# Counting the next places of a sort on in PSUM, and spreading the rows that padding reads

**Profile.** The page is one execution under the profiler, slowest core; times in us unless marked ns, Lnnn a source line. Parts: engine busy times, 40 slices in busy tenths (PEclk is TensorE's granted clock), DMA queues, the critical chain, the costliest instruction groups (busy, mean ns, idle before and its releaser), DMA issues. The chain is left out here.

```text
span 5481.6 us, 84513 instructions
## 1 busy us (share of the span) xinstructions
PE 3436.3 (63%) x18854; PEld 2395.6 (44%) x18855; DVE 2979.6 (54%) x7781; ACT 2242.8 (41%) x6113; POOL 2626.3 (48%) x2634
## 2 busy tenths in 40 slices
PE   6745666666656888888888885661175555455542
PEld 2312222222223666666666664551165445445542
DVE  7975555555655333333333337971198555455547
ACT  1405555555654444444444448971197000000002
POOL 3775444444553555555555550077600544545542
PEclk8957777778877888888888887885587777777766
DMA  5322222122221666656666575463443221222213
GB/s 166 110 88 67 60 65 63 59 61 65 61 68 56 191 190 186 195 186 188 188 191 188 184 173 222 169 241 114 130 194 87 58 49 47 53 53 53 56 41 39
DMA packets 314711, 638.06 MB, mean 116 GB/s; under 512 B 54382, under 2 KB 188567, under 8 KB 306551
## 3 DMA queue, kind: packets, MB, share of 16 engines
q0 software_dynamic: 99440, 246.85, 16.9%
q1 hardware_dynamic: 172984, 266.76, 15.7%
q10 hardware_dynamic: 42192, 123.38, 6.1%
HBM read 424.53 MB, written 212.24 MB: 116 GB/s over the span
## 5 line engine op out<-in xcount | busy, mean ns | idle before, releaser
L367 POOL DMA_INDIRECT rec_d<-arena x830 | 887.8, 1070 | 815.8 <-issue 520.7
L853 POOL DMA_INDIRECT arena<-b_tab,arena x880 | 839.2, 954 | 730.4 <-DVE arena L874 405.8
L767 PE MATMUL psum<-arena 128*128 128x440 f16 x3360 | 776.5, 390 | 369.5 <-DVE arena L626 140.8
L626 DVE TENSOR_SCALAR arena<-iota_t,arena 128x880 f16<-128x880 f16 x840 | 516.1, 664 | 545.9 <-remote 320.5
L461 ACT ACTIVATE arena<-arena 128x128 f16<-128x128 f16 x1680 | 568.5, 388 | 469.9 <-remote 333.1
L767 PEld LDWEIGHTS psum<-arena 128*128 128x128 f16 x3360 | 344.2, 106 | 803.5 <-DVE arena L626 322.1
L1569 PE MATMUL psum<-arena,x_sb 128*128 128x129 f32 x2304 | 398.3, 347 | 454.2 <-DVE x_sb L1456 320.9
L964 PE MATMUL psum<-weT,arena 128*128 128x256 f32 x1760 | 627.6, 443 | 31.9 <-DVE arena L874 21.9
L1448 DVE TENSOR_TENSOR arena<-psum,arena 128x258 f32 x880 | 375.3, 426 | 476.9 <-remote 282.2
L1569 PEld LDWEIGHTS psum<-arena,x_sb 128*128 128x128 f32 x2304 | 375.7, 257 | 480.4 <-issue 192.3
L1255 POOL DMA_INDIRECT arena<-x_tab,arena x304 | 299.9, 987 | 556.1 <-DMA x_tab<-arena 295.9
(11 more groups left out here) (251 smaller groups left out, 5920.5 us busy)
## 6 DMA issues: line engine op xcount, KB each, us to landing
z_d<-arena ACTq DMA_DIRECT2D x220, 512.0 KB
arena<-z_d SPq DMA_DIRECT2D x44, 2560.0 KB
arena<-rec_d SPq DMA_DIRECT2D x220, 260.0 KB
arena<-in_edge_attr SPq DMA_DIRECT2D x83, 640.0 KB
arena<-early_d SPq DMA_DIRECT2D x34, 516.0 KB
arena<-b_tab,arena POOLq DMA_INDIRECT x880
rec_d<-arena POOLq DMA_INDIRECT x831
early_d<-arena POOLq DMA_DIRECT2D x9, 1032.0 KB
```

Of the source, the lines that this page charges most:

```text
L367: nc.gpsimd.indirect_dma_start(rec_rows, bass.IndirectOffsetOnAxis(e_idx[:, s, k:k + 1], 0), e_buf[:, s, k, :], None).then_inc(s_es[s], 16)
L626: nc.vector.tensor_scalar(hot_tile[:, s, :].rearrange("p (a b) -> p a b", b=TILE_RUN), iota_t[:, :, 0:TILE_RUN], tile_f[:, bass.ds(t, 1)], ...
L767: last = nc.tensor.matmul(bank(4 + 2 * k + h)[:, 0:HALF], hot_lane[:, s, k, :], hot_tile[:, s, h * HALF:(h + 1) * HALF], start=start, stop ...
L853: nc.gpsimd.indirect_dma_start(bg[:, s, k, :], None, b_tab, bass.IndirectOffsetOnAxis(rec[:, s, k, H:H + 1].bitcast(I32), 0)).then_inc(s_b ...
```

**Starting point.**

| what | before |
|---|---|
| time without the profiler, median | 3955.68 us |
| span of the profiled execution | 5481.6 us |
| mean granted TensorE clock | 0.784 |
| busy: PE / DVE / ACT / POOL | 3436.3 / 2979.6 / 2242.8 / 2626.3 us |
| last source place (L598) starts | 363.8 us |
| list one-hots (L626), first and last start | 384.4 and 1733.5 us |
| scatters (L367), first and last start | 66.3 and 1709.7 us |
| gathers of B (L853), first and last start | 1748.7 and 3280.5 us |
| idle of DVE before L626, releaser "remote" | 320.5 us in 76 waits |
| idle of ACT before L461, releaser "remote" | 333.1 us |

**Computes.**

```python
edge_index = jnp.stack([src, dst])
x = _layernorm(x + L0(x, edge_attr_128, ..., edge_index))
x = _layernorm(x + L1(x, edge_index, ...))

# L0: per edge a product with W, a batch norm over all edges, a gated message
z = jnp.concatenate([node_feats[src], node_feats[dst], edge_feats], axis=1) @ W.T + b
z = (z - mean(z)) * jax.lax.rsqrt(var(z) + BN_EPS) * gamma + beta
msg = jax.nn.sigmoid(z[:, :H]) * jax.nn.softplus(z[:, H:])
return node_feats + jnp.zeros_like(node_feats).at[src].add(msg)

# L1: per node the mean of x over incoming edges, its distance, a small MLP
msg_sum = jax.ops.segment_sum(x[src], dst, num_segments=N)
cnt = jax.ops.segment_sum(jnp.ones_like(dst, dtype=x.dtype), dst, num_segments=N)
feature_diff = jnp.tanh(jnp.linalg.norm(x - msg_sum / jnp.maximum(cnt, 1.0)[:, None], axis=1, keepdims=True))
h = x + ALPHA * (jax.nn.relu(x @ W1 + b1) @ W2 + b2) * feature_diff
return layernorm(h) * gamma + beta
```

**Change tried.** The running place of each key and column is kept in one PSUM region for each of the two passes. It is opened once by a matrix product, and written once by VectorE with the starts (tile start plus the counts of the columns before). Each group then adds its ranks, is read by the maximum, and is moved on by two more products. The scans of the one-hots and the running sums are gone; the destination loop is unrolled by two, with two one-hot buffers. Padding reads rows 6250 to 6265 of B, and in the second layer one row per lane of 128 zero rows behind x1.

```diff
-                def sum_columns(dest, hots):
-                    return nc.vector.tensor_tensor_scan(dest, not_first[:, 0:dest.shape[1]], hots, 0.0, ALU.mult, ALU.add)
+                def chain_starts(places, counted, n):
+                    upto, first = chain[:, 0, 0:n * G_IN], chain[:, 1, 0:n * G_IN]
+                    after(nc.vector.tensor_tensor_scan(upto, not_first[:, 0:n * G_IN], counted, 0.0, ALU.mult, ALU.add))
+                    after(nc.vector.tensor_tensor(first, upto, counted, ALU.subtract))
+                    after(nc.vector.scalar_tensor_tensor(by_col(places), tstart[:, 0:n].unsqueeze(2).broadcast_to([P, n, G_IN]), float(P), by_col(first),
+                                                         ALU.mult, ALU.add))
...
+                dve.wait_ge(s_open, 1)
+                chain_starts(CHAIN_S, COUNT_S, BLOCKS)
...
                     if b + 2 < NB:
                         hot(hot_s[:, (b + 2) % 4, :], hi_s, b + 2).then_inc(s_hr, 1)
-                        dve.wait_ge(s_hr, b + 3)
-                        sum_columns(upto_s[:, (b + 2) % 3, :], hot_s[:, (b + 2) % 4, :]).then_inc(s_up, 1)
...
-                    if b + 3 < NB:
-                        run_src(b + 3)
                     dve.wait_ge(s_rg, b + 1)
-                    after(nc.vector.tensor_reduce(pos10, by_col(bank(b % 2)[:, 0:HB]).rearrange("p b c -> p c b"), op=ALU.max, axis=AX_X))
-                    nc.vector.tensor_scalar(p_i, pos10, -BIG, None, ALU.add).then_inc(s_rd, 1)
+                    nc.vector.tensor_reduce(pos10, by_col(CHAIN_S).rearrange("p b c -> p c b"), op=ALU.max, axis=AX_X).then_inc(s_rd, 1)
                     dve.wait_ge(s_rd, b + 1)
+                    after(nc.vector.tensor_scalar(p_i, pos10, -BIG, None, ALU.add))
...
-                def next_hot(b):
-                    nc.vector.tensor_tensor(run_d, run_d, by_col(upto_d)[:, :, G_IN - 1], ALU.add).then_inc(s_card, 1)
-                    hot(hot_d, hi_d, b).then_inc(s_hd, 1)
-                    dve.wait_ge(s_hd, b + 1)
-                    sum_columns(upto_d, hot_d).then_inc(s_upd, 1)
+                def next_hot(b, s):
+                    hot(hot_d[:, s, :], hi_d, b).then_inc(s_hd, 1)
...
-                with dve.Fori(2, NB) as it:
+                with dve.Fori(1, NB // 2) as it:
+                    for h in range(2):
...
-                after(nc.vector.tensor_scalar(l1_idx[:, 0:G * EARLY], l1_idx[:, 0:G * EARLY], early_key, None, ALU.add))
+                padded = l_words[:, 0:SLOTS]
+                after(nc.vector.tensor_scalar(padded[:, 0:G * EARLY], l1_loc[:, 0:G * EARLY], 0.0, early_key, ALU.is_gt, ALU.mult))
+                after(nc.vector.tensor_tensor(l1_idx[:, 0:G * EARLY], l1_idx[:, 0:G * EARLY], padded[:, 0:G * EARLY], ALU.add))
+                after(nc.vector.tensor_scalar(padded, l1_loc[:], 0.0, pad_row, ALU.is_equal, ALU.mult))
+                after(nc.vector.tensor_tensor(l1_idx[:], l1_idx[:], padded, ALU.max))
...
+                nc.tensor.matmul(CHAIN_S, onesb, opening[:, 0:HB], start=True, stop=True)
+                nc.tensor.matmul(CHAIN_D, onesb, opening[:, 0:HK], start=True, stop=True).then_inc(s_open, 1)
...
-                def ranks(region, hots, upto):
-                    nc.tensor.matmul(region, tribig, hots, start=True, stop=False, skip_group_check=True)
-                    nc.tensor.matmul(region, onesb, upto, start=False, stop=False, skip_group_check=True)
-                def before(region, run):
-                    return nc.tensor.matmul(region, onesh, run.unsqueeze(2).broadcast_to([P, run.shape[1], G_IN]),
-                                            start=False, stop=True, skip_group_check=True)
+                def ranks(places, hots):
+                    return nc.tensor.matmul(places, tribig, hots, start=False, stop=False, skip_group_check=True)
+                def move_on(places, hots):
+                    nc.tensor.matmul(places, restb, hots, start=False, stop=False, skip_group_check=True)
+                    nc.tensor.matmul(places, identb[:], hots, start=False, stop=False, skip_group_check=True)
...
                     pe.wait_ge(s_hr, b + 1)
-                    pe.wait_ge(s_up, b + 1)
-                    if b >= 2:
-                        pe.wait_ge(s_rd, b - 1)
-                    ranks(bank(b % 2)[:, 0:HB], hot_s[:, b % 4, :], upto_s[:, b % 3, :])
+                    ranks(CHAIN_S, hot_s[:, b % 4, :]).then_inc(s_rg, 1)
                     if ab < BLOCKS:
                         less(ab, 0)
-                    pe.wait_ge(s_run, b + 1)
-                    before(bank(b % 2)[:, 0:HB], run_s[:, b % 4, :]).then_inc(s_rg, 1)
+                    pe.wait_ge(s_rd, b + 1)
+                    move_on(CHAIN_S, hot_s[:, b % 4, :])
...
-                def rank_dst(b):
+                def rank_dst(b, s):
+                    if not (isinstance(b, int) and b == 0):
+                        pe.wait_ge(s_card, 4 * b - 3)
+                        move_on(CHAIN_D, hot_d[:, 1 - s, :])
                     pe.wait_ge(s_hd, b + 1)
-                    pe.wait_ge(s_upd, b + 1)
-                    pe.wait_ge(s_card, 5 * b + 1)
-                    ranks(bank(0)[:, 0:HK], hot_d, upto_d)
-                    before(bank(0)[:, 0:HK], run_d).then_inc(s_rgd, 1)
+                    ranks(CHAIN_D, hot_d[:, s, :]).then_inc(s_rgd, 1)
```

More of the change, by code:

```diff
@@ L111, in build @@
         z_d = nc.dram_tensor("z_d", (P, SLOTS // 4, 4 * Z), F32).ap()
-        x1_tab = nc.dram_tensor("x1_tab", (ROWS + EARLY_BLOCKS * P, H + 1), F32).ap()
+        PAD_ROW, EARLY_ROW = ROWS, ROWS + P
+        x1_tab = nc.dram_tensor("x1_tab", (EARLY_ROW + EARLY_BLOCKS * P, H + 1), F32).ap()
         early_d = nc.dram_tensor("early_d", (P, EARLY, G * (H + 1)), F32).ap()
@@ L170, in build @@
         NB = T_PAD // G_IN
-        BIG = float(2 ** 17 + 1)
+        BIG = float(2 ** 17)
         FILLED = 7
@@ L200, in build @@
         hot_c = tmp([2, HK], BF16)
-        hot_d = tmp([HK], BF16)
-        upto_d = tmp([HK], BF16)
+        hot_d = tmp([2, HK], BF16)
         not_first = tmp([HK], BF16)
@@ L207, in build @@
         minus = tmp([P], BF16)
-        onesh = tmp([P], F16)
-        run_s, run_d = tmp([4, BLOCKS], F16), tmp([KEYS], F16)
+        restb = tmp([P], BF16)
         total = tmp([KEYS], F32)
@@ L217, in build @@
         zeros = tmp([REC], F32)
+        lane, lane_row, pad_dst, pad_row = tmp([1], I32), tmp([1], I32), tmp([1], I32), tmp([1], F32)
         pos10, pos_d = tmp([G_IN], F32), tmp([G_IN], F32)
@@ L222, in build @@
         hot_tile = tmp([HOTS, SLOTS], F16)
-        upto_s = tmp([3, HB], BF16)
+        tmp([3 * SLOTS - HOTS * SLOTS // 2], F32)
+        chain = arena[:, list_at:list_at + 2 * HK].rearrange("p (a n) -> p a n", a=2)
         l_words = arena[:, list_at:list_at + 3 * SLOTS]
@@ L239, in build @@
         s_turn, s_sp_turn = sem("pool_turns"), sem("sync_turns")
+        s_lane0 = sem("lane_numbers")
         s_tail0, s_zero, s_last = sem("last_tiles_zeroed"), sem("zeros_ready"), sem("last_tiles_known")
@@ L248, in build @@
         s_hs, s_cs = sem("src_hot_to_count"), sem("src_counted")
-        s_hr, s_rg, s_rd, s_run = sem("src_hot"), sem("src_ranks"), sem("src_ranks_read"), sem("src_before")
+        s_hr, s_rg, s_rd = sem("src_hot"), sem("src_ranks"), sem("src_ranks_read")
+        s_open = sem("chain_banks_opened")
         s_row = sem("rows_known")
@@ L260, in build @@
         s_off, s_lane, s_val = sem("lane_distances"), sem("lane_values"), sem("list_values")
-        s_up, s_upd = sem("src_columns_summed"), sem("dst_columns_summed")
         edge_in = edge[0:P * T_IN, :].rearrange("(p t) f -> p t f", p=P)
-        N_CONST = 14
+        N_CONST = 13
         AB_COUNT, AB_GAP, AB_FIRST = 84, 5, 0
@@ L267, in build @@
         COUNT_S, COUNT_D = bank(3)[:, 0:HB], bank(7)[:, 0:HK]
+        CHAIN_S, CHAIN_D = bank(0)[:, 0:HB], bank(1)[:, 0:HK]
         def by_col(v):
@@ L313, in _ @@
                 sp.dma_start(x1_tab[0:ROWS, :].rearrange("(p b) f -> p (b f)", p=P), pad_rows[:, 0:BLOCKS * (H + 1)]).then_inc(s_blank, 16)
+                sp.dma_start(x1_tab[PAD_ROW:PAD_ROW + P, :], pad_rows[:, 0:H + 1]).then_inc(s_blank, 16)
                 with sp.Fori(1, N_GROUPS_IN // IN_SLOTS) as it:
@@ L321, in _ @@
                     load(g, g % IN_SLOTS)
-                sp.wait_ge(s_blank, 16)
+                sp.wait_ge(s_blank, 32)
                 sp.wait_ge(s_blk, 3)
@@ L333, in _ @@
                 nc.gpsimd.memset(x_sb[:, BLOCKS - 1, :], 0.0).then_inc(s_ci, 1)
+                nc.gpsimd.iota(lane, [[1, 1]], base=0, channel_multiplier=1).then_inc(s_lane0, 1)
                 nc.gpsimd.memset(zeros, 0.0).then_inc(s_zero, 1)
@@ L339, in _ @@
                 nc.gpsimd.memset(onesb, 1.0).then_inc(s_const, 1)
-                nc.gpsimd.memset(onesh, 1.0).then_inc(s_const, 1)
                 nc.gpsimd.memset(not_first, 1.0).then_inc(s_const, 1)
                 pool.wait_ge(s_zero, 1)
```

(82 more changed lines are left out.)

**After the run.** Change in run time: -2.8%.

The changed kernel takes 3838.22 us (3835.88 to 3839.47, four runs), the kernel before beside it 3950.39 us: a ratio of 0.9721, 95% interval 0.9702 to 0.9741, so 112 us are gone where about 40 were forecast.

The account below looks back on a forecast made before the run. The sort was to end when both list and GpSimd's scatter finished, ScalarE pacing the list and the scatter able to follow; 36 + 12 - 7, about 40 us less, gave 3915 us, range 3870 to 3948.

Parts of the forecast that it names:

- about 40 were forecast: Whole kernel: 36 us from source turns plus 12 from list turns minus 7 spent, about 40 us less.
- a scan holds up the scatter issued beside it: Sort, GpSimd: a scatter issued beside a VectorE scan takes 1.91 us instead of 0.97.
- 79 us for these hold-ups: Sort, GpSimd: without scans up to 0.94 us times 84, 79 us, comes back to GpSimd.
- much of it came back where GpSimd waits for filled buffers anyway: Scatter: much of the 79 us falls in buffer waits; about 45 us can move the scatter's end.
- 36 us from shorter source turns: Source loop: 33 turns without tables lose about 1.1 us each, 36 us; the list starts that much earlier.
- 12 us from list turns: List loop: VectorE loses some 1.5 us a turn, but only 0.1 to 0.2 us times 84 counts, about 12 us.
- 7 us spent: VectorE: new chain starts and padding operations cost about 7 us.
- the turns which also make tables keep their 3.48 us: Source loop: no gain in 49 table turns; table products and the serial chain of one PSUM region hold the rhythm.
- the way to a slower kernel: 49 table turns: nothing of the serial chain hidden, 69 us against 36 gained, about 3989 us; slower by over 0.3%: 0.08.
- ScalarE then sets the list's pace: List loop: ScalarE, also filling record buffers in three of four turns, sets the pace once VectorE loses some 1.5 us.
- The spread padding rows I count as nearly nothing: Padding reads of table rows: spreading them was counted as nearly nothing.

**Why the gain was larger than predicted.**

The main cause: GpSimd's scatter of the edge records set the end of the sort, and the scans on VectorE held it up. In the kernel with only the padding changed, which still has the scans (called the old sort here), the 830 scatters took 892.7 us of GpSimd's time, without the scans 800.4 us; the stage behind the sort started at 1238.4 and at 1169.2 us, 69 us apart, of which 61 are left at the end of the two profiled executions. The second cause: padding that all read one row of a table made the last gathers of both layers late. Timed alone, the counting in PSUM made the kernel 55 us faster and the padding part 45 us; that is 100 of the 112 us measured for both, and the other 12 were not traced.

- That a scan holds up the scatter issued beside it, 1.91 us in place of 0.97, was right. Nearly every long scatter of the old sort overlaps a scan.
- The prediction allowed 79 us for these hold-ups and then said that much of it came back where GpSimd waits for filled buffers anyway. This is the step that failed. GpSimd hardly waits for buffers: in the old sort 4.6 us over 830 scatters, when the profile is not stretched. The 295 us of such waiting in the stretched profile of before, in the row below, are not there in the old sort's profile:

```profile
L367 POOL DMA_INDIRECT rec_d<-arena x830 | 887.8, 1070 | 815.8 <-issue 520.7 <-ACT arena L423 295.1
```

- The hold-ups came to 92 us of busy time. The first scatter of the changed kernel started 11 us later and the gaps between its scatters came to 12 us more, which left 69 us at the end of the sort. That 79 lies near 92 is luck: 79 is one hold-up of 0.94 us taken for the 84 scans of one pass, but there were 168 scans in two passes, with 0.55 us each on average.
- The sum was then taken along VectorE and ScalarE instead: 36 us from shorter source turns, 12 us from list turns, 7 us spent. These terms were not the ones that moved the end. The source turns without tables shortened by 0.71 us (3.30 to 2.59) where 1.1 was forecast, and the list started 22 us earlier (362.0 to 340.0 us). But with a spare one-operand maximum of 1.20 us in each turn of both loops the list started at 364.7 us, and the kernel took the same time, 0.9702 of before against 0.9721. That VectorE's shorter turns bring the gain is refuted by this. So the direction was forecast rightly, but from terms that did not bring it.
- That the turns which also make tables keep their 3.48 us was right: the chain of one PSUM region fits in, and VectorE waits 1.2 to 1.5 us for it in the turns read. So the way to a slower kernel, in which nothing of that chain is hidden (69 us), did not come about.
- That ScalarE then sets the list's pace missed: in the list it waits for the scatter to empty a record buffer, 1.71 us in one turn and 58 us over the whole list loop, and in the old sort already 2.78 us in one turn and 83 us in all. The list turns read went from 9.50 to 8.95 us, where 0.1 to 0.2 us less was forecast: they follow the scatter.
- "The spread padding rows I count as nearly nothing" was wrong by 45 us. With only B's padding back on one row, the first layer's last sum came 20.5 us later and the kernel lost 0.4 to 0.6%. The row per lane behind x1 shortened the second layer's end by 9 us (11.6 to 2.6 us from the last gather to the products behind it). The rest of the 45, some 15 us, was not traced. With the padding part the indirect DMAs take 0.946 us in place of 0.954 (gathers of B), by estimate some 20 us over the 2591 of the kernel; which line does that, and whether it brings the rest, was not tried.

The Trainium skill, page "SBUF — State Buffer", section "Who interferes with whom", says that a VectorE instruction with two inputs in SBUF contends with a GpSimd instruction that reads SBUF, and that a reduction never does on trn2. The runs agree for long instructions: a two-operand addition of 1.18 us made a scatter take 1.91 us, a one-operand maximum of 1.20 us left it at 0.96 us.

**What to carry to other kernels.**

Where GpSimd issues indirect DMAs back to back, count its busy and idle time first, and look at what VectorE runs beside each long one: here a maximum of 1.20 us with one SBUF operand, or one of 0.67 us that reads PSUM, left a scatter at 0.96 us, and a scan or addition of 1.2 us with two SBUF operands held one up by as much as 0.95 us. Padding that reads a table should be spread over rows, above all where whole tiles of it come last. And when an execution's span is far from its time without the profiler, take the waits of the old kernel from a small variant that profiles cleanly, before deciding which engine sets the pace.

**What the runs showed of the hardware that was not expected.**

A 1.2 us scan or addition of two SBUF operands held up a scatter of 0.96 us by up to 0.95 us; a maximum of the same length with one operand did not. The one-hots of 0.40 us read two operands in SBUF as well, and yet beside them the changed kernel's scatters took 0.964 us on average. In tiles that are all padding, gathers that read one row had the last sum start 12.8 us after the last issue, with 16 rows 3.3 us; how the memory serves one row was not looked into. All indirect DMAs of the kernel took 0.946 instead of 0.954 us (gathers of B, mean) once the padding part was in, also with B's padding on one row; the cause stays open.
